# Non-local attention block: Phi projected for four tiles at once, in split fp32r

### Which function is being tuned?

```python
# x: (2, 256, 80, 80) f32; all weights and biases f32; n = 6400 positions, CI = 128
g_x     = proj(x, g_w, g_b)          # (b, n, 128)
theta_x = proj(x, theta_w, theta_b)  # (b, n, 128)
phi_x   = proj(x, phi_w, phi_b)      # (b, 128, n)
f = einsum('bnc,bcm->bnm', theta_x, phi_x)
f_div_C = softmax(f, axis=1)         # over n, the theta positions
y = einsum('bnm,bmc->bnc', f_div_C, g_x)
out = proj(y, W_w, W_b) + x
```

### Which lines change?

Phi and g are projected once for four tiles (at step 4 of the period ahead of the group). For Phi, x and w_phi are split into fp32r high and low parts (x on ScalarE and GpSimd, once per group), and three products replace the plain fp32 matmul. phi's high part is rounded by ScalarE straight from PSUM, its low part is made by VectorE. The low parts of the probabilities overwrite the scores, which are double-buffered. In each step the products come before the scores. In the head, theta strips (now in `y_pair`) alternate with the first tile's scores, and the second tile's scores use both buffer sets; two matmuls on constant data go first, and weights are loaded in another order. The first image's output is spread over two periods, and the last tile's first low parts are halved.

```diff
@@ TensorE
-            def project(T, par, into, signal):
-                pe.wait_ge(x_tile_in[par], (T - par) * 8 + 16)
-                for k in range(KC):
-                    nc.tensor.matmul(into[:, 0:P], w_phi[:, k, :], x_tile[par][:, k, :],
-                                     start=k == 0, stop=k == KC - 1)
-                for k in range(KC):
-                    last = nc.tensor.matmul(into[:, BANK:BANK + CI], x_tile[par][:, k, :], w_g[:, k, :],
-                                            start=k == 0, stop=k == KC - 1)
-                last.then_inc(signal, 1)
+            def project(G):
+                into = pair[projection(G) % 2]
+                if G == 0:
+                    pe.wait_ge(w_phi_ready, 1)
+                await_pair(projection(G))
+                pe.wait_ge(x_ready, G + 1)
+                parts = ((w_phi_lo, x_hi), (w_phi_hi, x_lo), (w_phi_hi, x_hi))
+                for i, (stationary, moving) in enumerate(parts):
+                    for k in range(KC):
+                        nc.tensor.matmul(into[:, 0:GCOLS], stationary[:, k, :], moving[:, k, :],
+                                         start=i == 0 and k == 0, stop=i == len(parts) - 1 and k == KC - 1)
+                for t in range(GROUP):
+                    for k in range(KC):
+                        last = nc.tensor.matmul(into[:, BANK + t * CI:BANK + (t + 1) * CI],
+                                                x_group[:, k, t * P:(t + 1) * P], w_g[:, k, :],
+                                                start=k == 0, stop=k == KC - 1)
+                last.then_inc(pair_filled, 1)
@@ VectorE
+            def project(G):
+                made = pair[projection(G) % 2]
...
+                dve.wait_ge(pair_filled, projection(G) + 1)
...
+                for t in range(GROUP):
+                    columns = slice(t * CI, (t + 1) * CI)
+                    nc.vector.tensor_tensor(g_full[G % 2][:, columns], made[:, BANK:][:, columns], bias_g[:, :], ALU.add)
+                dve.wait_ge(phi_hi_ready, G + 1)
+                nc.vector.scalar_tensor_tensor(out=phi_lo[G % 2][:, :], in0=made[:, 0:GCOLS],
+                                               scalar=bias_phi[:, :], in1=phi_hi[G % 2][:, :].bitcast(f32),
+                                               op0=ALU.add, op1=ALU.subtract).then_inc(pair_drained, 1)
@@ all engines: the order
+        def walk(theta, project, score, products, output, close):
+            theta(0, 0)
+            project(0)
+            step = 0
+            for j in range(1, STRIPS):
+                theta(0, j)
+                while strips_before_step(step) <= j:
+                    score(0, step)
+                    step += 1
+            for j in range(step, STEPS):
+                score(0, j)
+            close(0)
+            for T in range(1, LAST + 3):
+                own, _, multiplies = runs(T)
+                if T == TILES:
+                    for i in range(STRIPS):
+                        theta(1, i)
+                for j in range(STEPS):
+                    if j == PROJ_AT and own and T % GROUP == GROUP - 1 and T < LAST:
+                        project((T + 1) // GROUP)
+                    if T == TILES + 2:
+                        for i in OUTPUT_BEFORE.get(j, ()):
+                            output(0, i)
+                    if multiplies:
+                        products(T - 2, j)
+                    if own:
+                        score(T, j)
+                    if T == TILES + 1:
+                        for i in OUTPUT_AFTER.get(j, ()):
+                            output(0, i)
+                    if is_last(T):
+                        for i in range(strips_after(j - 1) if j else 0, strips_after(j)):
+                            output(B - 1, i)
+                close(T)
@@ memory and pieces
-        probs_lo = sb("probs_lo", [P, N], f32r)
+        probs_lo = [sb(f"probs_lo{i}", [P, N], f32r, over=scores_at[i]) for i in range(2)]
+        OUTPUT_AFTER = {1: (0,), 2: (1,), 4: (2,), 6: (3,)}
+        OUTPUT_BEFORE = {1: (4,), 3: (5,), 4: (6,), 5: (7,)}
+        LAST_PIECES = ((0, BANK), (BANK, PAIR)) + tuple((start(j), end(j)) for j in range(1, STEPS))
+        HEAD_SCORES = ((0, STEPS - 1),) + tuple((1, j) for j in range(1, STEPS, 2))
@@ TensorE, before the first theta strip
+            pe.wait_ge(warm_ready, 1)
+            for width in WARM:
+                nc.tensor.matmul(y_pair[1][:, 0:width], scores[1][:, 0:P], scores[1][:, 0:width], start=True, stop=True)
```

More of the change, by code:

```diff
@@ L51, in build_non_local_block, with sb @@
     with ctx:
-        def sb(name, shape, dt=f32):
-            return ctx.enter_context(nc.sbuf_tensor(name, shape, dt))
+        place = [-(-nc.sbuf_base // 64) * 64]
+        def sb(name, shape, dt=f32, over=None):
+            at = place[0] if over is None else over
+            if over is None:
+                place[0] += -(-math.prod(shape[1:]) * 4 // 64) * 64
+            return nc.alloc_sbuf_tensor_at(name, shape, dt, offset=at)
         def sem(name):
@@ L96, in build_non_local_block @@
         weights_in = sem("weights_in")
-        x_tile_in = [sem(f"x_tile_in{i}") for i in range(2)]
+        x_group_in = sem("x_group_in")
+        x_hi_ready = sem("x_hi_ready")
+        x_ready = sem("x_ready")
+        w_phi_hi_ready = sem("w_phi_hi_ready")
+        w_phi_ready = sem("w_phi_ready")
         stage_in = [sem(f"stage_in{i}") for i in range(STAGES)]
@@ L151, in strips_after @@
             return STRIPS if j == STEPS - 1 else strips_behind(j)
[L153 to L159, removed]
+        WEIGHTS = 4
+        OUTPUT_AFTER = {1: (0,), 2: (1,), 4: (2,), 6: (3,)}
+        OUTPUT_BEFORE = {1: (4,), 3: (5,), 4: (6,), 5: (7,)}
+        assert all(end(j) >= (i + 1) * STRIP for j in OUTPUT_AFTER for i in OUTPUT_AFTER[j])
@@ L161, in runs @@
+        assert all(any(i in OUTPUT_AFTER[k] for k in OUTPUT_AFTER) or any(i in OUTPUT_BEFORE.get(k, ()) for k in range(j + 1))
+                   for j in range(STEPS) for i in range(STRIPS) if i * STRIP < end(j))
         def runs(T):
-            if not isinstance(T, int):
-                return True, True, True, True
-            return T <= LAST, 1 <= T <= LAST + 1, T >= 2, T < LAST
+            return T <= LAST, 1 <= T <= LAST + 1, T >= 2
         def is_last(T):
-            return isinstance(T, int) and T == LAST + 2
@@ L173, in build_non_local_block @@
[L173 to L183, removed]
+            return T == LAST + 2
+        VECTOR_PIECE = 1
+        LAST_PIECES = ((0, BANK), (BANK, PAIR)) + tuple((start(j), end(j)) for j in range(1, STEPS))
@@ L185, in since, with pieces, hi_count, lo_count @@
+        def pieces(U):
+            if U == LAST:
+                return LAST_PIECES
+            return tuple((start(steps[0]), end(steps[-1])) for steps in CHUNK_STEPS)
+        def hi_count(U, i):
+            return U * CHUNKS + i + 1
+        def lo_count(U, j):
+            return U * CHUNKS + (j if U == LAST else next(k for k, steps in enumerate(CHUNK_STEPS) if j in steps)) + 1
         def since(T, first):
             return not isinstance(T, int) or T >= first
-        def extra(T):
-            return sum(STRIPS * (T >= b * TILES) + HB * STRIPS * (T > b * TILES + 2) for b in range(1, B))
@@ L196, in period_base @@
[L196 to L217, removed]
@@ L219, in output_use @@
-        def output_use(b, j, o):
[L221 to L241, removed]
+        def strips_before_step(j):
+            return sum(i * STRIP < end(j) for i in range(STRIPS))
+        HEAD_SCORES = ((0, STEPS - 1),) + tuple((1, j) for j in range(1, STEPS, 2))
+        def head_use(T, j):
+            return STRIPS + HEAD_SCORES.index((T, j))
@@ new lines, in build_non_local_block, with number, theta_use @@
+        pair_use = {}
+        def number(*key):
+            pair_use[key] = len(pair_use)
+        walk(theta=lambda b, j: number("theta", b, j) if b else None,
+             project=lambda G: number("project", G),
+             score=lambda T, j: None if (T, j) in HEAD_SCORES else number("score", T, j),
+             products=lambda U, j: None,
+             output=lambda b, j: [number("output", b, j, o) for o in range(HB)],
+             close=lambda T: None)
+        def theta_use(j):
+            return pair_use["theta", 1, j]
@@ L243, in y_buffer, with projection, use, scores_of @@
+        def projection(G):
+            return pair_use["project", G]
+        def use(T, j):
+            return pair_use["score", T, j]
+        def scores_of(T, j):
+            if (T, j) in HEAD_SCORES:
+                return y_pair[head_use(T, j) % 2], head_filled, head_drained, head_use(T, j)
+            return pair[use(T, j) % 2], pair_filled, pair_drained, use(T, j)
+        def output_use(b, j, o):
+            return pair_use["output", b, j, o]
         def y_buffer(par, j):
             return (par * STEPS + j) % 2
+        def g_of(U):
+            return g_full[U // GROUP % 2][:, U % GROUP * CI:(U % GROUP + 1) * CI]
```

(194 more changed lines are left out.)

274 lines of the change are left out of this document (68 added, 206 removed).

### Where does the old version spend its time?

The page is one execution under the profiler, slowest core; times in us unless marked ns, Lnnn a source line. Parts: engine busy times, 40 slices in busy tenths (PEclk is TensorE's granted clock), DMA queues, the critical chain, the costliest instruction groups (busy, mean ns, idle before and its releaser), DMA issues.

```text
span 1911.9 us, 23654 instructions
## 1 busy us (share of the span) xinstructions
PE 1896.1 (99%) x8856; PEld 1561.0 (82%) x8856; DVE 1654.8 (87%) x2550; ACT 1291.8 (68%) x918; POOL 1537.1 (80%) x603
## 2 busy tenths in 40 slices
PE   8999999999999999999999999999999999999998
PEld 5888888888888888888777888888888888888885
DVE  4888888888888888888688888888888888888887
ACT  2777777677677677677555767767767767767762
POOL 0888888888888888888466888888888888888883
PEclk9999999999999999999999999999999999999999
DMA  6000000000000000000443000000000000000106
GB/s 212 9 9 7 9 9 6 9 7 9 9 6 9 9 6 9 9 6 9 142 141 96 7 9 6 9 9 6 9 9 7 9 9 7 9 9 6 61 1 223
DMA packets 52784, 54.53 MB, mean 29 GB/s; under 512 B 3520, under 2 KB 50624, under 8 KB 52672
## 3 DMA queue, kind: packets, MB, share of 16 engines
q1 hardware_dynamic: 51136, 52.44, 8.6%
q10 hardware_dynamic: 1536, 0.59, 0.1%
HBM read 39.91 MB, written 13.11 MB: 28 GB/s over the span
## 4 chain that ended last, share of the span: by engine, by line
PE 97%; DMA 1%; DVE 1%; ACT 0%; SPq 0%; issue 0%; DVEq 0%
PE y_pair L397 44%; PE pair L397 44%; PE pair L480 2%; PE pair L409 2%; PE pair L406 2%; PE pair L422 2%; DMA out_dram<-stage 1%; ACT scores L533 0%; DVE scores L675 0%; DMA stage<-in_x_dram 0%; DMA w_theta<-in_theta_wT_dram 0%; DVE y_sum L687 0%; DVE stage L635 0%; DVE probs_lo L644 0%; DVE theta_lo L714 0%
## 5 line engine op out<-in xcount | busy, mean ns | idle before, releaser
L571 POOL TENSOR_TENSOR probs_lo<-scores,probs_hi 128x2048 fp32r<-128x2048 f32 (+2 forms) x399 | 1453.2, 3669 | 100.0 <-ACT probs_hi L508 100.0
L675 DVE TENSOR_SCALAR_CACHE_REDUCE scores<-pair 128x1024 f32<-128x1024 f32 (+1 forms) x700 | 776.4, 1109 | 125.1 <-PE pair L397 66.3
L508 ACT ACTIVATE probs_hi<-scores 128x2048 fp32r<-128x2048 f32 (+2 forms) x400 | 615.2, 1539 | 324.6 <-PE y_pair L397 321.5
L687 DVE TENSOR_TENSOR y_sum<-y_pair,y_sum 128x1024 f32<-128x1024 f32 (+1 forms) x686 | 761.2, 1110 | 79.8 <-PE y_pair L397 3.9
L533 ACT ACTIVATE scores<-scores,neg_max 128x6400 f32<-128x6400 f32 x100 | 565.9, 5659 | 4.1 <-DVE neg_max L698 4.1
L397 PE MATMUL pair<-theta_hi,phi_lo 128*128 128x512 f32 (+1 forms) x1300 | 409.5, 390 | 3.2 <-DVE scores L675 2.4
L397 PE MATMUL y_pair<-probs_hi,g_lo 128*128 128x512 f32 (+1 forms) x1300 | 400.9, 383 | 3.1 <-DVE y_sum L687 2.4
L397 PE MATMUL pair<-theta_lo,phi_hi 128*128 128x512 f32 (+1 forms) x1300 | 400.0, 383 | 0.0
L397 PE MATMUL y_pair<-probs_lo,g_hi 128*128 128x512 f32 (+1 forms) x1300 | 398.8, 382 | 0.0
L397 PE MATMUL y_pair<-probs_hi,g_hi 128*128 128x512 f32 (+1 forms) x1300 | 398.6, 382 | 0.0
L397 PE MATMUL pair<-theta_hi,phi_hi 128*128 128x512 f32 (+1 forms) x1300 | 398.3, 381 | 0.0
(11 more groups left out here) (32 smaller groups left out, 596.3 us busy)
## 6 DMA issues: line engine op xcount, KB each, us to landing
stage<-in_x_dram SPq DMA_DIRECT2D x56, 400.0 KB, 4.2
x_tile<-in_x_dram SPq DMA_DIRECT2D x100, 128.0 KB, 2.2
out_dram<-stage SPq DMA_DIRECT2D x24, 400.0 KB, 3.9
scores<-in_x_dram SPq DMA_DIRECT2D x4, 800.0 KB, 5.3
out_dram<-scores SPq DMA_DIRECT2D x4, 800.0 KB, 4.0
w_theta<-in_theta_wT_dram ACTq DMA_DIRECT2D x1, 128.0 KB, 4.3
w_phi<-in_phi_wT_dram ACTq DMA_DIRECT2D x1, 128.0 KB, 5.7
w_g<-in_g_wT_dram ACTq DMA_DIRECT2D x1, 128.0 KB, 6.2
```

Of the source, the lines that this page charges most:

```text
L508: nc.scalar.activation(chunk(probs_hi, k), chunk(scores[q], k), ACT.Copy).then_inc(hi_ready, 1)
L571: nc.gpsimd.tensor_tensor(probs_lo[:, columns], scores[q][:, columns], probs_hi[:, columns].bitcast(f32), ALU.subtract).then_inc(lo_ready, 1)
L675: nc.vector.tensor_scalar(columns_of(scores[par], j), pair[step_buffer(T, par, j)][:, 0:end(j) - start(j)], 0.0, None, ALU.add, ALU.max, a ...
L687: made = nc.vector.tensor_tensor(columns_of(y_sum, j), products_of, columns_of(y_sum, j), ALU.add)
```

### What were the times without the change?

| | |
|---|---|
| time, median of 3 | 1914.59 us (1914.17 to 1914.73) |
| profiled execution: time / span | 1913.66 / 1911.9 us |
| TensorE matmul busy | 1896.1 us (99%), granted clock 1.00 |
| VectorE, ScalarE, GpSimd busy | 1654.8 (87%), 1291.8 (68%), 1537.1 us (80%) |
| chain of waits that ended last | TensorE 97% |
| TensorE idle before the last tile's products, at 1875.73 and 1877.96 us | 1.74, 0.63 us |
| TensorE, 977 to 1018 us (first image's output in it) | 40.93 of 41.00 us busy |

### Faster or slower?

The edit hardly moved the run time (-0.23%).

The kernel after takes 1910.88 us (median of ten executions; 1910.08 to 1911.10) against 1914.59 us (1913.09 to 1918.93); the ratio is 0.9977, 95% interval 0.9967 to 0.9986. It is faster by 3.7 us, where 26 were forecast. The profiled execution of after has a span of 1908.4 us, 3.5 less than before.

A forecast was written before the change was run, and what follows sets the result against it. TensorE was taken to bound the kernel; savings of 18 (steady groups), 5 (head), 1 (first output) and 2 us (last tile) sum to 26, giving 1888 us, 1881 to 1898 for 8 in 10.

The forecast's parts named there:

- the steady stretches: Periods behind the head: a group's projection costs about 3.0 us against 3.76 for four tiles, saving some 18 us over 24 groups.
- TensorE as the bound: Whole kernel: TensorE is busy 1896.1 of 1911.9 us, so only its issue time and few holes count.
- the term for Phi: Group's projection: Phi becomes six 512-column fp32r matmuls of 0.227 us each, 1.36 us.
- g at 1.48 us per group: Group's projection: g stays as it was, four tiles at 0.37 us each, 1.48 us.
- the slower matmuls behind a projection: Step behind a group's projection: the slow step and a changeover cost 0.18 us per group.
- GpSimd's subtraction of x "within its slack": GpSimd loses one small and gains one large subtraction, which fits within its slack.
- The head, 5 us shorter: First score to third tile: 6 us are stalls on VectorE and softmax; scores between theta strips, four PSUM buffers, return about 5.
- The first output, 1 us shorter: First image's output: it overruns its matmuls by about 1.7 us; spread over two tiles it may return 1.
- Products before scores, at no cost: Each step: products are ready earlier and scores are overwritten only after being read, so the order costs nothing visible.
- The last tile, 2 us shorter: Before the last tile's products: holes of 1.74 and 0.63 us shrink with half-sized first pieces, giving 2 us.
- The rival, that copying and adding up a group's results stalls TensorE in every group (1945 us): Draining a group, some 2.3 us, stalls TensorE in each of 25 groups, 57 us: 1945 us; chance of slower 0.03.

### Why was the prediction wrong?

The main cause of the outcome: TensorE paid 3.37 us for the projection of four tiles where it had paid 3.78, which gave 10.4 us in the steady stretches (23 groups for 93 single tiles; forecast 18 in all); the head, up to the end of the third tile's period, became 5.1 us longer (forecast 5 shorter); and the stretch with the first output 2.4 longer (forecast 1 shorter). The end gave 0.56 (forecast 2). The balance is 3.5 us in the profiled executions. That the kernel would be faster held. Of the 22.5 us missing, the head has 10.1, the group's price 7.6, the first output 3.4 and the end 1.4.

- **TensorE as the bound, and the term for Phi**: right. It is 99% busy, and Phi's six matmuls took 1.36 us as forecast.
- **g at 1.48 us per group**: mis-sized, it measured 1.70. The forecast took 0.37 us for one tile's four instructions, from the start of the first to the start of the matmul behind them; but the eight instructions of a projection took 0.81 us, 0.101 each, and sixteen in a row take 0.106 each. Against that, the slower matmuls behind a projection were forecast at 0.18 and measured 0.10.
- **GpSimd's subtraction of x "within its slack"**: wrong, and as large an error as that of g (0.21 against 0.22 us per group). GpSimd is busy 82% on average, but the 2.4 us of the subtraction fall in one period of four, just ahead of a low part of the probabilities that TensorE needs. With the subtraction left out behind the first group the kernel took 1904.89 us against 1910.88, and the group cost 3.16 instead of 3.37 us. With it moved behind that period's low parts the kernel took 1915.97 us: 23 projections then waited for x. So GpSimd's queue is full in that period, and either place in it costs TensorE time. In the period behind a projection GpSimd rests 2.97 us (ahead of its low part at 465.35 us), so another place may be free; none was run.
- **The head, 5 us shorter**: the step that failed most. The forecast took nearly all of TensorE's idle time up to the third tile for stalls that more PSUM buffers and another order (theta strips alternating with tile 0's scores) would remove. It left out that tile 0's first product waits for its softmax, 11.6 us from its last scores in each order run: VectorE's copy out of PSUM and maximum 1.9, the exponential 5.75, rounding 1.07, GpSimd 2.8. Tile 1's scores, which run meanwhile, became shorter (12.0 us before, 8.5 after, from tile 0's last scores to tile 1's), and TensorE then stood 2.76 us. The forecast also did not follow what the first group's projection needs when it stands behind one theta strip: x loaded, x and w_phi rounded, and two subtractions. TensorE stood 2.95 us for them and then had a mean granted clock of 0.65 from 14.3 to 19.2 us. With the first projection behind four strips the kernel took 1907.16 us, and with all strips before tile 0's scores as well 1906.19: the early projection cost 3.7 us and, with it late, the alternation 1.0. Of the 5.1 us these two leave 0.8 that no run explains.
- **The first output, 1 us shorter**: wrong by 3.4 us. With the eight output strips in one period again the kernel took 1912.29 us and the stretch was as long (101.32 against 101.13 us), so spreading was not the cause. Of the 2.36 us lost, 0.78 lie ahead of the second image's theta strips and 0.87 ahead of an output strip, both ended by VectorE's copy of the last scores out of PSUM (920.57 to 921.35 and 989.15 to 990.02, counted from 0.12 us behind the start of the last 256-column matmul), and about 0.3 are a whole group's projection (some 3.16, since leaving out the subtraction of x left this stretch at 101.11 us) where three tiles' (2.84) stood. The other 0.4 stay open. At both places the kernel before had no such hole (its next matmul started 0.12 us behind the last, at 919.49 and 976.99).
- **Products before scores, at no cost**: not borne out. In the new order a period ends with scores, and the two holes of 0.78 and 0.87 us are waits for those scores to be copied; in the old order it ended with products. That the order makes these holes, and part of the 2.76 us in the head, is argued; no run put the order back.
- **The last tile, 2 us shorter**: mis-sized, 0.56. The holes changed place, not size: 1.33 us ahead of the last tile's first product and 1.02 for GpSimd inside the tile before it, 2.35 in all, where 1.74 and 0.63 stood.
- **The rival, that copying and adding up a group's results stalls TensorE in every group (1945 us)**: right to be doubted. TensorE has no wait for phi's low part or for g's adds, and the matmuls behind the projection lose only 0.10 us.

The chain of softmax behind tile 0's scores, as the chain of waits of after shows it (start, us, what):

```profile
45.92 1.64 PE pair L452 x6
...
47.58 1.59 DVE scores L752 x4
...
49.27 0.17 DVE neg_max L778
...
49.46 5.75 ACT scores L602 x2
...
55.23 1.07 ACT probs_hi L571
...
56.37 2.36 POOL probs_lo L656
58.73 0.41 POOL g_lo L673
```

Each line begins where the one above ends, within 0.1 us, and the first product starts at 59.20 us, when g's low part is there. TensorE had finished tile 1's scores nearly 3 us earlier, so with products first nothing that quickens those scores could show at the end.

### What carries over to other kernels?

Before counting idle time in a pipeline's head as gain, follow the chain from the first tile's last input to its first dependent matmul: where other work runs beside a chain of fixed length, shortening that work only turns it into a wait. An engine's mean busy share does not show that a burst fits: look at the period in which the new work falls, at what stands behind it in that queue, and at where the engine rests. Price a matmul from a long run of its own kind, since the split of a short group into its parts moves time from one to the next.

### What did the runs show of the hardware?

A wait of about 3 us on TensorE cost a second time: behind both such holes in the head of after the granted clock read 0.65 and 0.50 over the next 4.9 and 3.0 us, and the six 512-column matmuls of the first product took 2.72 us (59.20 to 61.92) instead of 1.36. With the first projection behind four strips only the second hole was left (2.74 us), and the first product behind it again took 2.72 us (55.73 to 58.45).
